# Two-layer transformer block: feed-forward inputs transposed by DMA instead of TensorE, a fourth pair of PSUM banks, and the attention's inputs on a new table of steps

## The edit

- Inputs of passes 1 to 7: the tiles are read, normalised and stored to a DRAM buffer `s_x` (bf16) during the gate and up moments of the pass before, one in every six moments. At the start of the down stage, 16 DMAs with transpose bring them into the input buffer `XF`, which is split into two halves. TensorE's transposes of these tiles, and ScalarE's copies of them out of PSUM, are gone.
- Banks 6 and 7 become a fourth pair of banks, except in the 48 moments of the tail's pass.
- The chain's layer norms are spaced six moments apart instead of five.
- In the attention, a table (`next_inputs`) says at which step which input tile is read and transposed, and four more tiles are done before the first step. ScalarE copies two query units ahead of its work on the output.
- In the attention, the reciprocal roots are taken by ScalarE (Ln, then Exp with scale -0.5) instead of VectorE's Newton steps.
- The three weights of attention 0 are loaded as f32 in 24 pieces by the queue of SyncE and cast by GpSimd instead of by DMA; the first four input tiles are loaded ahead of them.
- In pass 4, silu is written with Tanh on ScalarE and one more operation of VectorE for each moment; the tail's scaling of the probabilities is done two slots earlier.

```diff
+    s_x = internal("s_x", [1024, 1024], BF16)
...
-            return kb(8 * ((t // 4) % 5))
+            return kb((0, 8, 16, 24, 32, 196, 0, 8)[t // 4])
...
-            if u < 32:
+            if u < 38:
                 return XI(u)
             if u < 40:
-                return f32(96 + 4 * (u % 4))
+                return f32(104 + 4 * (u - 38))
...
+        def next_inputs(n):
+
+            if 7 <= n <= 14:
+                return ((12,), (13, 14), (15,), (16, 17), (18,), (19, 20), (21,), (22, 23))[n - 7]
+            if 19 <= n <= 28:
+                return (n + 5,)
+            return {29: (34, 35), 30: (36, 37), 31: (38, 39)}.get(n, ())
+
+
+
+        PAIR, BEFORE = [], []
+        for B in range(8):
+            for i in range(56):
+                n = 3 if B == TAIL_PASS and i < 48 else 4
+                k = 56 * B + i
+                p = 0 if k == 0 else (PAIR[k - 1] + 1) % n
+                BEFORE.append(max([q for q in range(k) if PAIR[q] == p], default=None))
+                PAIR.append(p)
...
-                for dh in range(2):
+            def values(t, halves=(0, 1)):
+                for dh in halves:
                     b = work(("V", t, dh))
                     if dh == 0:
                         wait_free(pe, ("X", t))
...
-                pe.wait_ge(S["wv_in"], 16)
-                for t in range(4):
-                    values(t)
+                for dh in range(2):
+                    pe.wait_ge(S["w_cast"], 4 * dh + 4)
+                    for t in range(4):
+                        values(t, (dh,))
                 for t in range(4, 8):
                     x_tile(t)
                 for t in range(4, 8):
                     values(t)
-                pe.wait_ge(S["wq_in"], 16)
-                pe.wait_ge(S["wk_in"], 16)
+                pe.wait_ge(S["w_cast"], 24)
                 for cc in range(8):
                     for hf in range(2):
                         b = work(("M", cc, hf))
@@ -355,18 +384,20 @@
                                             A[:, WK0 + dd * 1024 + hf * 512: WK0 + dd * 1024 + (hf + 1) * 512],
                                             start=(dd == 0), stop=(dd == 7))
                         fill(("M", cc, hf), ins)
+                x_tile(8)
+                x_tile(9)
                 for hf in range(2):
                     wait_free(pe, ("M", 7, hf))
-                queries(0, range(8))
+                for i in range(4):
+                    queries(0, range(2 * i, 2 * i + 2))
+                    if i in (1, 2):
+                        x_tile(9 + i)
                 for n in range(32):
                     if n:
                         p_tiles(n - 1)
                     scores(n)
-                    if 4 <= n < 28:
-                        x_tile(n + 4)
-                    if n >= 29:
-                        x_tile(32 + 2 * (n - 29))
...
-                x_tile(38)
-                x_tile(39)
+                for u in next_inputs(31):
+                    x_tile(u)
                 weighted(31)
 
             def pair_wait(k):
-                if k >= 3:
-                    pe.wait_ge(S["pair_free"], k - 2)
+                if BEFORE[k] is not None:
+                    pe.wait_ge(S["pair_free"], BEFORE[k] + 1)
+                if PAIR[k] == 3 and BEFORE[k] is None:
+                    for u in (38, 39):
+                        wait_free(pe, ("X", u))
+                if PAIR[k] == 3 and k > 56 * TAIL_PASS > BEFORE[k]:
+                    for dh in range(2):
+                        wait_free(pe, ("TO", dh))
 
             def gate_up(B):
                 for i in range(48):
                     k, hc, half = 56 * B + i, i // 2, i % 2
                     ch = 24 * B + hc
                     pair_wait(k)
+                    if k == 2:
+                        pe.wait_ge(S["o_apply"], 32)
                     if half == 0:
                         pe.wait_ge(S["gu_in%d" % (ch % 4)], 16 * (ch // 4 + 1))
                     for sel, sem in ((0, "gate"), (1, "up")):
                         w = GU0 + (ch % 4) * 2048 + sel * 1024
                         for cc in range(8):
-                            ins = pe.matmul(bank(2 * (k % 3) + sel), A[:, w + cc * 128:w + (cc + 1) * 128],
-                                            A[:, XF0 + cc * 1024 + half * 512: XF0 + cc * 1024 + (half + 1) * 512],
+                            ins = pe.matmul(bank(2 * PAIR[k] + sel), A[:, w + cc * 128:w + (cc + 1) * 128],
+                                            XF(half)[:, cc * 512:(cc + 1) * 512],
                                             start=(cc == 0), stop=(cc == 7))
                         ins.then_inc(S[sem], 1)
...
-                    if B < 7 and j < 7:
-                        for jj in ((0, 1) if j == 0 else (j + 1,)):
-                            x_tile(xf_unit(B + 1, jj))
                 if B < 7:
-                    for jj in (6, 7):
-                        wait_free(pe, ("X", xf_unit(B + 1, jj)))
+                    pe.wait_ge(S["xf_tr"], 256 * (B + 1))
...
+
+                pe.wait_ge(S["pair_free"], max(k for k in range(56 * TAIL_PASS) if PAIR[k] == 3) + 1)
...
+            def variances(keys, lo):
+
+                k = len(keys)
+                o = 3 * (turn[0] % 4)
+                turn[0] += 1
+                settle()
+                step(dv.tensor_scalar(out=VQ[:, o:o + k], in0=VR[:, lo:lo + k], scalar1=1.0, scalar2=None, op0=ALU.mult))
+                dv.tensor_scalar(out=NG[:, o:o + k],
+                                 in0=MV[:, 2 * lo:2 * (lo + k)].rearrange("p (a b) -> p a b", b=2)[:, :, 0],
+                                 scalar1=-1.0, scalar2=None, op0=ALU.mult).then_inc(S["vr"], 1)
+                count["vr"] += 1
+                V[keys[0]] = (count["vr"], count["dve"], o, k)
+                for i, key in enumerate(keys):
+                    R[key] = (0, RS[:, o + i:o + i + 1], NB[:, o + i:o + i + 1])
...
-                for u in range(0, 8, 2):
+                for u in range(0, 12, 2):
                     x_stats((u, u + 1))
-                    normal([("x", u), ("x", u + 1)], 1)
-                    if u % 4 == 2:
+                    variances([("x", u), ("x", u + 1)], 1)
+                    if u in (2, 6):
                         for t in range(u - 2, u + 2):
                             x_evac(t)
+                for t in range(8, 12):
+                    x_evac(t)
...
-                    if 4 <= n < 28:
-                        x_evac(n + 4)
-                    if n >= 29:
-                        x_evac(32 + 2 * (n - 29))
-                        x_evac(33 + 2 * (n - 29))
-                    us = (n + 5,) if 3 <= n < 27 else (32 + 2 * (n - 28), 33 + 2 * (n - 28)) if 28 <= n < 32 else ()
+                    for u in next_inputs(n - 1):
+                        x_evac(u)
+                    us = next_inputs(n)
...
+                    scale = DQ
+                    if B == TAIL_PASS:
+
+                        step(dv.scalar_tensor_tensor(out=SG(i), in0=SG(i), scalar=1.0, in1=bank(2 * PAIR[k]), op0=ALU.add,
+                                                     op1=ALU.mult))
+                        settle()
+                        scale = 0.5 * DQ * DQ
                     dv.wait_ge(S["up"], 48 * B + i + 1)
                     dv.scalar_tensor_tensor(out=A[:, H0 + hc * 1024 + half * 512: H0 + hc * 1024 + (half + 1) * 512],
-                                            in0=bank(2 * (k % 3) + 1), scalar=DQ, in1=SG(i), op0=ALU.mult, op1=ALU.mult
+                                            in0=bank(2 * PAIR[k] + 1), scalar=scale, in1=SG(i), op0=ALU.mult, op1=ALU.mult
                                             ).then_inc(S["pair_free"], 1)
-                    if i // 5 < len(chain):
-                        t = chain[i // 5]
+                    if i // 6 < len(chain):
+                        t = chain[i // 6]
                         c = C_OF[t]
...
-                    if B < 7 and i in (40, 46):
-                        u = xf_unit(B + 1, (i - 40) // 6)
+                    if B < 7 and i % 6 == 2:
+                        u = xf_unit(B + 1, i // 6)
                         x_stats((u,))
                         normal([("x", u)], 1)
...
-                    p = 2 * (k % 3)
-                    us = (xf_unit(B + 1, j + 2),) if B < 7 and j < 6 else ()
-                    if us:
-                        x_stats(us)
+                    p = 2 * PAIR[k]
                     settle()
+                    if B < 7 and j == 3:
+
+                        dv.wait_ge(S["xst"], xf_unit(B + 1, 7) + 1)
...
-
-                    yield
-                    yield
                     for hf in range(2):
                         wait_free(dv, ("TA", bt, hf))
                     step(dv.tensor_tensor(out=LE[:, 1:2], in0=LS[:, 0:1], in1=LS[:, 1:2], op=ALU.add))
@@ -816,6 +869,9 @@
                     settle()
```

(182 more changed lines are left out.)

90 lines of the change are left out of this document (37 added, 53 removed).

## What the kernel has to compute

```
# x: [16, 2048, 1024] f32; ln = layer norm without gain
x = x + ln(attn0(ln(x)))      # one head of 1024, causal softmax, scale 1/32
x = x + ln(ffn0(ln(x)))       # h = silu(x Wg^T) * (x Wu^T); h Wd^T; hidden 3072, int weights / 127
x = x + ln(attn1(ln(x)))      # with gain and bias; 16 heads of 64, two windows of 32 keys,
                              # A[s,j,k] = sum_d Q K_win[j] Kp_win[k] / 8, masked, softmax over (j,k),
                              # Z = P V_win[j] Vp_win[k], out = Z Wo + input, layer norm
x = x + ln(ffn1(ln(x)))
```

## The kernel as it stood

| what | value |
| --- | --- |
| median of 3 runs | 2780.07 us (2776.26 to 2934.45) |
| the profiled execution | 2773.14 us, span 2771.6 us (slowest of 8 cores) |
| cores | 2760.6 to 2771.6 us, granted clock 0.985 to 0.987 |
| TensorE busy | 2622.9 us (95%) |
| VectorE, ScalarE, GpSimd busy | 1214.2, 703.4, 509.6 us |
| TensorE busy in 0 to 70 us, 70 to 150 us | 38.41 of 70, 65.63 of 80 |
| in 150 to 300, 300 to 500, 500 to 700 us | 137.59 of 150, 179.50 of 200, 167.65 of 200 (granted clock 0.98, 0.97, 0.91) |
| in 960 to 1200, 1200 to 1500 us | 240.00 of 240, 300.00 of 300 |
| VectorE busy in 960 to 1200 us | 129.97 of 240 |
| in 1740 to 2000 us (pass 4 with the tail) | 243.28 of 260 |

### Its profile

How to read it: one execution, slowest core, us unless ns; L and a number is a source line. 1 busy time by engine, 2 the same in 40 slices (tenths; PEclk the granted TensorE clock), 3 DMA queues, 4 the chain that set the end, 5 groups by cost and what they waited for, 6 DMA issues and landing times.

```text
span 2771.6 us, 39727 instructions; the slowest of 8 cores (2760.6 to 2771.6 us)
## 1 busy us (share of the span) xinstructions
PE 2622.9 (95%) x13280; PEld 1226.5 (44%) x13280; DVE 1214.2 (44%) x3575; ACT 703.4 (25%) x942; POOL 509.6 (18%) x252
## 2 busy tenths in 40 slices
PE   5879988977999999999999999999999999999998
PEld 2434434433444444444444444444444444444443
DVE  3144444443125555554555554334554453252123
ACT  2333233322112222122222222443122222121110
POOL 0021112101001341243134220220232122011002
PEclk9999999998999999999999999999999999999999
DMA  9299799976533344345334535823244332332212
GB/s 197 38 186 177 129 163 178 160 136 146 134 126 121 114 137 152 107 142 157 113 114 137 168 110 175 172 80 108 95 139 131 120 115 100 130 114 76 77 69 77
DMA packets 111946, 354.79 MB, mean 128 GB/s; under 512 B 9888, under 2 KB 9888, under 8 KB 111744
## 3 DMA queue, kind: packets, MB, share of 16 engines
q1 hardware_dynamic: 84480, 297.71, 32.8%
q0 software_dynamic: 27264, 54.53, 16.0%
HBM read 339.35 MB, written 103.02 MB: 160 GB/s over the span
## 4 chain that ended last, share of the span: by engine, by line
PE 83%; DVE 7%; issue 4%; DMA 3%; ACT 2%; POOL 2%; DVEq 0%; SPq 0%; another core or an unknown queue 0%; ACTq 0%; POOLq 0%
PE PS L397 43%; PE PS L417 24%; PE PS L333 3%; PE PS L288 3%; PE PS L309 3%; PE PS L276 2%; PE PS L266 2%; DMA A<-xa 1%; DVE BNS L576 1%; DVE BNS L579 1%; PE PS L354 1%; ACT A L869 1%; DMA A<-x_in 1%; PE PS L446 1%; POOL A L1101 1%
## 5 line engine op out<-in xcount | busy, mean ns | idle before, releaser
L397 PE MATMUL PS<-A 128*128 128x512 bf16 x6144 | 1336.9, 380 | 10.1 <-ACT A L915 6.1
L397 PEld LDWEIGHTS PS<-A 128*128 128x128 bf16 x6144 | 598.9, 98 | 735.3 <-issue 23.8
L417 PE MATMUL PS<-A 128*128 128x512 bf16 x3072 | 672.4, 379 | 0.0
L699 DVE SCALAR_TENSOR_TENSOR A<-PS,A 128x512 bf16<-128x512 f32 x384 | 263.0, 691 | 606.9 <-PE PS L397 480.4
L417 PEld LDWEIGHTS PS<-A 128*128 128x128 bf16 x3072 | 298.4, 98 | 351.1 <-issue 0.4
L940 ACT ACTIVATE A<-PS 128x512 f32<-128x512 f32 x384 | 220.9, 592 | 613.6 <-PE PS L397 597.4
L1116 POOL TENSOR_TENSOR A<-A 128x1024 f32<-128x1024 f32 x64 | 150.2, 2347 | 1192.5 <-DVE A L751 1192.5
L873 ACT ACTIVATE A<-PS 128x512 bf16<-128x512 f32 (+5 forms) x246 | 176.4, 728 | 580.4 <-PE PS L266 284.3
L576 DVE BATCH_NORM_STATS2 BNS<-A 128x6 f32<-128x512 f32 x160 | 110.1, 688 | 159.2 <-POOL A L1103 95.6
L1081 POOL TENSOR_TENSOR A<-A 128x1024 f32<-128x1024 f32 x32 | 75.1, 2348 | 565.5 <-ACT A L915 565.5
L869 ACT ACTIVATE A<-A,NB,RS 128x1024 bf16<-128x1024 f32 x96 | 118.0, 1236 | 170.0 <-DVE NB L613 169.9
(11 more groups left out here) (97 smaller groups left out, 1412.1 us busy)
## 6 DMA issues: line engine op xcount, KB each, us to landing
A<-s_gu SPq DMA_DIRECT2D x192, 512.0 KB, 3.7
A<-x_in SPq DMA_DIRECT2D x64, 512.0 KB, 17.4
A<-xa SPq DMA_DIRECT2D x64, 512.0 KB, 6.7
A<-xc SPq DMA_DIRECT2D x64, 512.0 KB, 5.2
s_gu<-gu POOLq DMA_DIRECT2D x24, 1024.0 KB, 38.6
xa<-A SPq DMA_DIRECT2D x32, 512.0 KB, 13.0
xb<-A SPq DMA_DIRECT2D x32, 512.0 KB, 2.6
A<-xb SPq DMA_DIRECT2D x32, 512.0 KB, 4.9
```

Source lines behind the costliest of these rows:

```text
L397: ins = pe.matmul(bank(2 * (k % 3) + sel), A[:, w + cc * 128:w + (cc + 1) * 128], A[:, XF0 + cc * 1024 + half * 512: XF0 + cc * 1024 + (ha ...
L417: ins = pe.matmul(bank(2 * (k % 3) + dh), A[:, H0 + hc * 1024 + dj * 128: H0 + hc * 1024 + (dj + 1) * 128], A[:, WD0 + hc * 1024 + dh * 51 ...
L699: dv.scalar_tensor_tensor(out=A[:, H0 + hc * 1024 + half * 512: H0 + hc * 1024 + (half + 1) * 512], in0=bank(2 * (k % 3) + 1), scalar=DQ, ...
```

## Expected

The prediction took TensorE to bound the kernel, busy 2622.9 of 2771.6 us. Its terms, 37 - 5 + 35 + 8 + 5 - 10 + 12 - 2 = 80 us, gave 2700 us from 2780.07 us, between 2655 and 2765 us.

## Timing with the edit

The kernel now needs 1.6% less time.

The changed kernel takes 2733.86 us (median of 4 runs) against 2779.34 us before. The ratio is 0.9837, with a 95% interval of 0.9814 to 0.9859: faster by 1.4 to 1.9%, which is clear of noise but under the 2% that the forecast held likeliest. In some executions of every kernel here (one of these four, 3086.34 us) cores of one die run at a lower granted clock for a stretch; the ratios and the medians over cores leave these out unless said otherwise. The profiled execution's cores span 2715.3 to 2729.6 us, with a granted clock of 0.987 to 0.992.

The account below looks back on a forecast made before the run.

Parts of the forecast that it names:

- transposes 37 us forecast: Feed-forward: seven of eight passes lose 64 TensorE transposes each, 448 at 0.082 us, together 37 us, all on the path.
- moved work 5 us forecast: Feed-forward: 5 us taken off the gain for late stores and pass starts.
- attention 38 us forecast: Attention: 35 us for normalised tiles, 8 for copies, 5 at the start, less 10 for ScalarE's table loads.
- tail 10 us forecast: Tail: 12 of 15.6 us of waits for scaled probabilities go; VectorE's second operation per moment may take 2 back.
- the 5 us of the forecast: Attention's start: about 5 us won, where the last weight landed only after 63.0 us and the same bytes must come.
- 35 us of them to the table: Attention: the new table takes tiles from short steps, removing 35 of 70.7 us of TensorE waits for normalised tiles.
- 8 us to the copies: Attention: 8 of the 17.3 us TensorE waits for copies ahead of the probabilities' transposes should go.
- Table loads of ScalarE: 10 us taken off: Attention: ScalarE's roots may cost table loads at each step, so 10 us comes off the gain.
- Work moved to other engines is free while they keep up: Whole kernel: only TensorE work and idle time removed count; moved work costs nothing while the other engines keep up.
- The transposing DMAs fit: Down stage: 2 MB of transposing DMAs hide in 84 us, even three times slower than a plain load's 21.1 us.
- The forecast's rival way to a slower kernel: Down stages: DMAs at a fifth of plain rate, TensorE awaits 21 us in seven passes; near 2850 us, slower 0.11.
- The fourth pair of banks was said to give little: Feed-forward: the fourth pair gives little, since gate and up matmuls wait for 10.1 us in all.

## Afterwards

### Why the prediction was right in its time and wrong in most of its terms

The forecast was 2700 us (2655 to 2765) with "faster by over 2%" as the likeliest; measured were 2733.86 us, 1.6% faster. So the way and the range held, and the likeliest class did not. The sum of 80 us of gain stands against 45.5 us. None of its four parts came within 10 us: transposes 37 us forecast and 25.2 us won, moved work 5 us forecast and 30.6 us lost, attention 38 us forecast and 51.8 us won, tail 10 us forecast and nothing won. That the time fell inside the range is in part the luck that the attention gave 13.8 us too much where the others gave 48.2 us too little.

- **Main cause of the outcome.** The attention became 51.8 us shorter (658.9 to 607.1 us); the feed-forward passes, which with the tail were to give 42 us net, lost 6.2 us. Undone one on top of the other, the attention took 607.1, 619.0, 630.5, 645.7 and 658.9 us. So table of tiles and roots on ScalarE together give 11.9 us; the order of ScalarE's query copies, once those two are gone, 11.5 us; the early loads of the feed-forward input tiles 15.2 us; and 13.2 us are left, of which about 5 us stand before the first step (weights through SyncE's queue, first tiles ahead of them: the 5 us of the forecast) and about 7 us at the end (the wait for the last output moved off the first gate matmul; this split is read, not run). Another sequence of undoing would share them out differently, and cores of one run differ by 6 to 14 us, so a single part is good to a few us.
- **The clock had no term.** Some 40 us of the 51.8 are waits of TensorE that are gone (idle 109.1 to 69.1 us), near the 38 us of the forecast. The other 12 us are TensorE's busy time for the same matmuls, 549.9 to 538.3 us, as the granted clock was at half for 20.5 us of the attention instead of 59.6 us: fewer long waits, fewer stretches at the lower clock.
- **These parts cover for each other.** With one alone undone the attention took 604.8 us (roots), 610.1 us (steps of the tiles) and 606.3 us (order of copies) against 607.1 us. One of them may go and the others still hold; with all three gone it took 630.5 us. The waits fell about as forecast (for normalised tiles from 70.7 to 40.6 us, for copies ahead of the probabilities' transposes from 17.3 to 5.1 us), but the forecast gave 35 us of them to the table and 8 us to the copies, as if waits of one name belonged to one cause. Table, roots and order give 23.4 us; much of the rest came from the early loads, 15.2 us, which the forecast did not name.
- **Table loads of ScalarE: 10 us taken off, none came.** With the roots back on VectorE the attention was 2.3 us shorter, within what the cores differ. One load of 1.283 us ahead of the first root serves all 32 steps of the attention. By the Trainium skill, "ScalarE: Activation LUTs", section "Table sets: the hidden batching unit", one set has both exp and ln; the trace agrees, with 1 load for all 76 Ln and Exp of the roots.
- **Transposes taken from TensorE: 37 us forecast, 25.2 us won.** The step that failed is the price of 0.082 us for one, the busy time of all 768 over their count. Busy time over count is the time of one more matmul only in long groups, not for eight that stand alone for 0.61 us: in the kernel before, the 320 in the attention took 30.0 us, 0.094 each, and the 448 in the down stages 33.0 us, 0.074 each, with start and end of each group under the matmuls beside it. The down stage fell from 86.5 to 82.9 us with 64 transposes less, 0.056 us each. Seven times 3.6 us are 25.2 us.
- **"Work moved to other engines is free while they keep up", with 5 us allowed: it cost 26.6 us in the gate and up stages without the tail's, and 4.0 us more in the down stages of passes 1 and 3.** This is the largest miss. In pass 0 VectorE waited 18.81 us for the next pass's first tile, loaded among 6 MB of down weights, and TensorE 10.9 us for VectorE; with the statistics of pass 0 at moments 16 to 44 and nothing else changed this stage fell from 178.8 to 168.3 us. In pass 1, the worst, VectorE was busy for 114.9 of 173.8 us, so its share of busy time gave no warning: VectorE and ScalarE waited for each other, ScalarE for the statistics of a tile with the next silus behind it, VectorE for those silus. With ScalarE's normalising issued one moment later and no work taken away, all four stages came to 165.8 us, all down stages to 82.9 us, 24.2 us less, while VectorE's busy time in pass 1 rose to 122.4 us. With that alone the kernel took 2702.92 us, 2.5% less than the fastest of the kernel before on the same chip (2771.21 us): this step is enough to explain why the change stayed under 2%.
- **The transposing DMAs fit**, as forecast: 22.7 to 25.7 us for sixteen, under a down stage of 82.9 us, and TensorE never waits for them. The forecast's rival way to a slower kernel, DMAs of 105 us a pass, is out. (Its 2850 us was 2700 plus seven times 21 us, without the delayed rows that it also named.)
- **The fourth pair of banks was said to give little.** With three pairs the gate and up stages of passes 0, 2, 5 and 6 took 12.8 us more, about one moment of 3.45 us each, and those of passes 1 and 3 nothing more. In the kernel before, TensorE waited 3.9 us for VectorE's products in all, so a pair more could have won no more than that; it pays here since the change itself made VectorE late.
- **Tail: 10 us net forecast, none came** (239.5 to 240.3 us). The step that failed is that a wait removed is time won: the 15.6 us of waits for the scaled probabilities fell to 5.7 us, but 6.6 us of waits for the exponentials and 2.3 us at the tail's start came in their place. The clock fell to half in the stage at most once on a core before, and up to three times after; but on the cores without such a drop the stage took 235.9 and 236.3 us before and 236.0 and 237.2 us after, so the clock is not where the gain went. The kernel has 14 table loads less (18 to 4, 1.283 us each), of which the stage shows nothing. No run was made for the tail, so what would shorten it stays open.

### What to carry to other kernels

When work moves to an engine that is busy for two thirds of a stage, look not at its share but at the order in which two in-order engines hand results to each other: an operation that waits for the neighbour should stand behind everything that does not. Look up, too, what the first load of the moved work meets in the queue. And where several parts of a change shorten one chain, undoing each alone may show nothing; undo them on top of each other before calling any of them worthless.

### What the runs showed of the hardware

- The scalar_tensor_tensor with which a Newton step on VectorE begins (one element a partition, both inputs in SBUF) takes 0.219 us. In the changed kernel, core 3, 34 of 558 took more than 0.4 us, about 1.46 us in the usual case; every one of the 34 overlapped a tensor_tensor of GpSimd with both inputs in SBUF and ended 0.014 to 0.025 us after it. In the kernel before none of 318 was longer than 0.4 us, and only one began within such an operation of GpSimd. In all, 40.6 us of VectorE's time went there. Operations with one input in SBUF did not suffer: of the feed-forward products (L755, other input in PSUM) 70 began within an operation of GpSimd, and the longest took 0.693 us. VectorE and GpSimd at one such meeting:

```profile
1017.25 1.47 DVE L632 SCALAR_TENSOR_TENSOR NT<-NY,NH 128x1 f32<-128x1 f32 x1
```

```profile
1016.35 2.35 POOL L1197 TENSOR_TENSOR A<-A 128x1024 f32<-128x1024 f32 x1
```

  GpSimd's ends at 1018.70 us, VectorE's at 1018.72 us. The Trainium skill, "SBUF — State Buffer", section "Who interferes with whom", says that "A DVE instruction with two SBUF inputs contends with a GpSimd instruction that reads SBUF"; the trace agrees.
- A DMA with transpose of a 512 x 128 bf16 block costs SyncE 1.23 us of issue (median), and sixteen 20.0 to 23.3 us; the last lands 1.5 to 2.7 us after its issue. So nearly all of the 22.7 to 25.7 us is issue, and 2 MB in that time are 82 to 93 GB/s. Whether an issue itself waits for the queue is not shown. The Trainium skill, "DMA: Bandwidth & Descriptors", section "Latency and other measured facts", has 261 GB/s as the effective bandwidth of a transposing DMA with a non-contiguous middle dimension; measured here is about a third, and for this kernel the measurement decides.
